# Message passing on 12,500 nodes: two gathered tiles of each block copied by columns, and window sums added up in PSUM

## The chip, the cores and the metric

The kernel runs on one core of a Trainium2 chip. The metric is the time on the device in microseconds, the median of several runs. A core has five engines that run their own instruction streams and meet at semaphores: TensorE (PE, matmuls into PSUM), VectorE (DVE), ScalarE (ACT), GpSimd (POOL, which here issues indirect DMAs) and SyncE (SP, which issues plain DMAs). Each stream is read by a sequencer. The sequencer runs register, wait and branch instructions itself and hands the others over to its engine.

## The reference

For every edge, the features of its source node and its own attributes go through a matmul and a relu; the messages are averaged by destination (`dst` is sorted); a second matmul, two normalisations and two residuals follow.

```python
msg = relu(concat([x[src], edge_attr]) @ W_msg + b_msg)              # 212500 x 128
summed = segment_sum(msg, dst); counts = segment_sum(ones, dst)
mean_msg = summed / maximum(counts, 1)
h = concat([x, mean_msg]) @ W_upd + b_upd                            # 12500 x 128
h = (h - mean(h)) * rsqrt(var(h) + 1e-5) * gamma + beta
out = layernorm(x + relu(h + x))
```

All data are float32, and features are 128 wide.

## The kernel before, in words

**Tiling.** The edges are cut into 104 blocks of 2048, a block into 16 tiles of 128 edges, or 4 groups of 4 tiles. The quarters 0 to 3 of a block (the loop over `s` in each engine's `run_block`) each work on one group. Since `dst` is sorted, a group's destinations lie within a window of 48 nodes. The nodes are cut into tiles of 120.

**Head.** The product y = x @ W_msg[:128] + b is made for all nodes and stored in HBM (`y_products`, `bias_y`). So a message needs only the row y[src] and the product of the edge attributes. Blocks 0 to 2 gather x itself and turn it on TensorE (`early`), since y isn't ready yet. Blocks 3 to 5 have all 16 tiles gathered from y.

**A block in the steady part.** SyncE loads the edge attributes, transposed. GpSimd issues one indirect DMA per tile (line 520), which gathers 128 rows of y into `rows`, a ring of 8 groups; it waits until VectorE has added the group that stood there. Tile 15 of each block isn't gathered. For it the 128 source columns are copied out of x, which stands transposed in SBUF (`acc`), into `turned_x`: 64 by VectorE (line 1000) and 64 by ScalarE (line 436), in each quarter 16 and 16, for the block that follows. Each is an instruction of 4 bytes per partition with the source address in a register, and a TENSOR_LOAD (line 299) fills 16 registers ahead of them, in the same quarter. The list of addresses comes from HBM for every block (`column_list`).

In a quarter, TensorE makes z (edge attributes times W_msg[128:], line 622, and for tile 15 the turned x times W_msg[:128], line 624). VectorE adds the gathered rows (line 1035), ScalarE applies the relu (line 447). TensorE multiplies the messages with a one-hot of the destinations (made by VectorE, line 859), which gives the window's sums (line 630) and counts (line 634) in a PSUM bank. These sums of group g - 1 are made behind z of group g. VectorE adds them into a ring of four segments in SBUF at a register's address (line 872). A segment holds the 120 nodes of a tile and the 48 of the overlap.

**The update.** Block b also updates node tile b - 2. VectorE's part of it is cut in four: the first (quarter 1) carries the overlap of a segment over to the next (line 923), the second (quarter 2) takes TensorE's products (lines 653 to 655) and ends with the moments of the first normalisation, the third (quarter 3) needs ScalarE's square root of them (line 424) and ends with the moments of the second, and the fourth (quarter 3) needs the second square root. In each quarter the update's part stands behind the column copies on VectorE, and the square root stands ahead of the column copies on ScalarE.

**Order.** It is the order in which the code is written, one stream for each engine; nothing is scheduled. Blocks 6 to 101 run in a loop of four blocks. The lines after the loops that test `violation` are a general path for inputs whose groups span more than a window. It doesn't run here.

## Time and profile before

| | us |
|---|---|
| runs | 2003.1, 2006.3, 2012.6; median 2006.28 |
| the profiled execution | 2006.81 |
| its span, first to last instruction | 2005.0 |
| PE / PEld busy | 1594.3 / 1549.3 |
| DVE busy | 1396.6 |
| ACT busy | 946.0 |
| POOL busy | 1501.9 |
| mean granted TensorE clock | 0.612 of full speed |

PEld is TensorE's weight load, which overlaps the matmuls. Register, wait and branch instructions are not counted as busy; where the trace shows them, they stand under the name of the engine's queue (DVEq, ACTq). "issue" names idle time in which an engine waited for nothing that the profile shows.

### The profile page before, as it was taken

How to read it: one execution, taken by the hardware profiler on the slowest of the kernel's cores; microseconds unless marked ns; L12 is line 12 of the kernel's file. 1: busy time of each engine (PE TensorE's matmuls, PEld its weight loads, DVE VectorE, ACT ScalarE, POOL GpSimd, SP SyncE). 2: the span in 40 equal slices, each digit the busy share in tenths (PEclk: the TensorE clock that was granted, in tenths of full speed). 3: DMA queues.
4: the chain of work that ended last, by engine and by line, in shares of the span. 5: the costliest groups of instructions: out<-in, count | busy, mean ns of one | idle time of the engine just before them, and what ended most of it. 6: DMA issues, size and time to landing. Idle time of an engine off the chain costs nothing.

```text
span 2005.0 us, 45381 instructions
## 1 busy us (share of the span) xinstructions
PE 1594.3 (80%) x9490; PEld 1549.3 (77%) x9490; DVE 1396.6 (70%) x9280; ACT 946.0 (47%) x6845; POOL 1501.9 (75%) x1575
## 2 busy tenths in 40 slices
PE   6989767777879777878878779878777887788776
PEld 5879767777878777878878779777777877788776
DVE  4467777767767667767767767667667667767674
ACT  1235555445455454454445444545545544545541
POOL 7777777777777777777777777777777777777773
PEclk8965677766555666555556655556666556556565
DMA  9744344434434334344344344343343343343341
GB/s 295 237 140 124 107 127 126 124 106 127 125 106 127 120 109 126 108 123 126 105 126 124 105 128 122 106 127 123 106 128 122 107 127 109 122 127 115 114 123 42
DMA packets 127598, 250.11 MB, mean 125 GB/s; under 512 B 46056, under 2 KB 85282, under 8 KB 113890
## 3 DMA queue, kind: packets, MB, share of 16 engines
q1 hardware_dynamic: 75337, 141.59, 21.3%
q0 software_dynamic: 50048, 102.60, 19.0%
q10 hardware_dynamic: 1921, 3.43, 0.6%
q14 instruction: 280, 2.29, 0.4%
q8 instruction: 12, 0.20, 0.0%
HBM read 234.43 MB, written 13.06 MB: 123 GB/s over the span
## 4 chain that ended last, share of the span: by engine, by line
POOL 72%; issue 23%; PE 2%; DVE 1%; DMA 1%; ACT 0%; POOLq 0%; SPq 0%; DVEq 0%
POOL rows L520 72%; PE banks L598 1%; DMA acc<-xT 1%; DVE acc L772 0%; DMA y_rows<-acc 0%; PE banks L624 0%; PE banks L622 0%; DMA rows<-y_rows,src_idx 0%; PE banks L609 0%; DVE most L788 0%; DVE least L786 0%; PE banks L653 0%; PE banks L630 0%; ACT rows L419 0%; DVE stats L909 0%
## 5 line engine op out<-in xcount | busy, mean ns | idle before, releaser
L520 POOL DMA_INDIRECT rows<-y_rows,src_idx x1468 | 1406.6, 958 | 447.7 <-issue 447.7
L630 PEld LDWEIGHTS banks<-onehot,msg 128*128 128x128 f32 x3328 | 667.4, 297 | 416.4 <-issue 273.7
L630 PE MATMUL banks<-onehot,msg 128*128 128x48 f32 x3328 | 684.0, 372 | 374.4 <-ACT msg L447 367.6
L622 PE MATMUL banks<-wm,edge_buf 128*128 128x128 f32 x3328 | 756.0, 397 | 0.0
L436 ACT ACTIVATE acc<-acc 128x4 uint8 x6208 | 633.4, 190 | 218.6 <-issue 215.6
L622 PEld LDWEIGHTS banks<-wm,edge_buf 128*128 128x128 f32 x3328 | 659.9, 293 | 0.0
L1000 DVE COPY acc<-acc 128x4 uint8 x6208 | 505.3, 197 | 183.6 <-issue 183.4
L447 ACT ACTIVATE msg<-msg 128x512 f32<-128x512 f32 x416 | 258.9, 622 | 278.0 <-DVE msg L1035 243.4
L1035 DVE TENSOR_TENSOR msg<-banks,rows 128x512 f32<-128x512 f32 x404 | 277.3, 686 | 149.8 <-DMA rows<-y_rows,src_idx 126.6
L424 ACT ACTIVATE stdev<-moments,eps 120x1 f32<-120x1 f32 (+1 forms) x206 | 60.7, 294 | 511.3 <-DVE moments L914 508.1
L859 DVE TENSOR_TENSOR onehot<-iota_f,dst_rel 128x192 f32<-128x192 f32 x416 | 146.4, 352 | 109.9 <-issue 106.1
L634 PEld LDWEIGHTS banks<-onehot,ones 128*128 128x128 bf16 x1664 | 161.1, 150 | 0.0
L634 PE MATMUL banks<-onehot,ones 128*128 128x48 bf16 x1664 | 138.3, 211 | 0.0
L872 DVE TENSOR_TENSOR acc<-acc,banks 128x96 f32 x416 | 103.5, 249 | 19.2 <-PE banks L634 16.2
L653 PE MATMUL banks<-wu,xT_buf 128*120 128x128 f32 x204 | 77.4, 483 | 0.0
L654 PE MATMUL banks<-wu,acc 128*120 128x128 f32 x210 | 66.3, 420 | 0.0
L909 DVE BATCH_NORM_STATS2 stats<-hid 120x6 f32<-120x128 f32 x204 | 60.0, 294 | 7.1
L520 POOL DMA_INDIRECT rows<-y_rows,first_idx x48 | 47.6, 992 | 14.9 <-issue 14.9
L920 DVE RECIPROCAL rstd<-stdev 120x1 f32<-120x1 f32 (+1 forms) x206 | 32.6, 158 | 37.3 <-ACT stdev L424 36.9
L624 PE MATMUL banks<-wm,acc 128*128 128x128 f32 x194 | 56.6, 391 | 0.0
L654 PEld LDWEIGHTS banks<-wu,acc 128*120 128x120 f32 x210 | 56.1, 322 | 0.0
L655 PEld LDWEIGHTS banks<-ident,acc 128*120 128x120 f32 x210 | 56.1, 322 | 0.0
(90 smaller groups left out, 721.4 us busy)
## 6 DMA issues: line engine op xcount, KB each, us to landing
edge_buf<-edgesT SPq DMA_DIRECT2D x104, 1024.0 KB
rows<-y_rows,src_idx POOLq DMA_INDIRECT x1468
acc<-xT SPq DMA_DIRECT2D x25, 256.0 KB, 6.5
y_rows<-acc SPq DMA_DIRECT2D x25, 256.0 KB, 5.2
xT_buf<-xT SPq DMA_DIRECT2D x102, 60.0 KB
x_buf<-x_rows SPq DMA_DIRECT2D x102, 60.0 KB
out<-out_buf SPq DMA_DIRECT2D x102, 60.0 KB
acc<-columns_of_blocks SPq DMA_DIRECT2D x97, 0.5 KB
```

The source lines that it names most:

```text
L436: ins = act.activation(x_bytes[:, 4 * to:4 * to + 4], x_bytes[:, bass.ds(value - COLUMN_BASE, 4)], ACT.Copy)
L447: act.activation(msg[:, s, :], msg[:, s, :], ACT.Relu).then_inc(relu_done, 1)
L520: pool.indirect_dma_start(into[:, j * F:(j + 1) * F], None, table, bass.IndirectOffsetOnAxis(ap=indices[:, tile:tile + 1].bitcast(U32), ax ...
L622: last = pe.matmul(z, edges[:, tile * P:(tile + 1) * P], wm[:, 1, :], start=True, stop=x_cols is None)
L630: pe.matmul(bank_sum, msg[:, s, j * F:(j + 1) * F], hot[:, j, :], start=(first and j == 0), stop=(final and j == GROUP - 1), skip_group_ch ...
L634: last = pe.matmul(bank_count, ones[:, :], hot[:, j, :].bitcast(BF16)[:, 1::2], start=(first and j == 0), stop=(final and j == GROUP - 1), ...
L653: pe.matmul(own, x_t(t), wu[:, 0, :], start=True, stop=True, skip_group_check=True)
L654: pe.matmul(summed, total(t), wu[:, 1, :], start=True, stop=True, skip_group_check=True)
L859: dve.tensor_tensor(onehot[:, s, :, :], iota_f[:, 0:WINDOW].unsqueeze(1).to_broadcast([P, GROUP, WINDOW]), dst_rel[:, b, s, :].unsqueeze(2 ...
L872: dve.tensor_tensor(ring[:, :, bass.ds(base, WINDOW)], ring[:, :, bass.ds(base, WINDOW)], sums[:, s % 2, 0:2 * WINDOW].rearrange("p (a w) ...
L1000: ins = dve.tensor_copy(x_bytes[:, 4 * to:4 * to + 4], x_bytes[:, bass.ds(value - COLUMN_BASE, 4)])
L1035: dve.tensor_tensor(msg[:, s, :], zp[:, s, :], rows[:, slot, :], ALU.add).then_inc(added[slot], 1)
```

## The change

- The last two tiles of a block, 14 and 15, are copied by columns instead of one, so 14 tiles a block are gathered. Of the 256 columns VectorE copies 112 and ScalarE 144: in each quarter two chunks of 14 and two of 18. The registers of a chunk are loaded behind the copies of the chunk before, those of a quarter's first chunk at the end of the quarter before.
- The window sums are no longer added by VectorE. TensorE adds them in PSUM, into one of four banks (4 to 7), at a register's address. Each bank is one segment, set to zero by VectorE in the update's third part. TensorE loads four places (registers) a block. Counts are made on 32 partitions, not 128.
- ScalarE copies the finished segment from its bank to SBUF in quarter 1, behind the relu (`copy_segment`). The update's first part on VectorE waits for that copy and stands in quarter 2 now, ahead of that quarter's sum. Its fourth part moves to quarter 0 of the block that follows. The update's own products go into the bank just copied.
- One one-hot of 16 tiles is made per block instead of four of 4 tiles.
- The list of addresses for the next block but one is waited for in quarter 3, no longer in quarter 0.

The core of the diff (the head's arithmetic for the places and the general path are left out):

```diff
-COLUMN_TILE = TILES - 1
-DVE_COLUMNS = 64
-ACT_COLUMNS = P - DVE_COLUMNS
+BANK = 512
+COLUMN_TILES = 2
+FIRST_COLUMN_TILE = TILES - COLUMN_TILES
+COLUMNS = COLUMN_TILES * P
+DVE_CHUNKS = (14, 14)
+ACT_CHUNKS = (18, 18)
+DVE_COLUMNS = GROUPS * sum(DVE_CHUNKS)
+COUNTED = 32
...
-            def columns(i, half, s):
-
-                slot = 1 - half
-                each = ACT_COLUMNS // GROUPS
-                at = DVE_COLUMNS + s * each
-                values = register_values(mybir.EngineType.Activation, column_at[0:1, slot, at:at + each],
-                                         COLUMN_BASE, COLUMN_BASE + 4 * (n_nodes - 1))
+            def load_columns(slot, at, many):
+                return register_values(mybir.EngineType.Activation, column_at[0:1, slot, at:at + many],
+                                       COLUMN_BASE, COLUMN_BASE + 4 * (n_nodes - 1))
+
+            def copy_columns(slot, at, values):
                 for e, value in enumerate(values):
-                    to = turned_at[slot] + at + e + COLS
+                    to = COLS + slot * COLUMNS + at + e
                     ins = act.activation(x_bytes[:, 4 * to:4 * to + 4], x_bytes[:, bass.ds(value - COLUMN_BASE, 4)],
                                          ACT.Copy)
                 ins.then_inc(act_columns, 1)
 
-            def relu(i, half, updates=True, ahead=False):
+            def copy_segment(i, half, bank, before):
+
                 b = block_of(i, half)
+                act.wait_ge(sums_ready, GROUPS * b)
+                if before:
+                    act.wait_ge(upd_step, STEPS * (b - 3) + 1)
+                act.activation(seg_sums[:, half, :, :].rearrange("p a n -> p (a n)"), banks[:, bank, 0:2 * SEG], ACT.Copy)\
+                   .then_inc(seg_copied, 1)
+
+            def relu(i, half, updates=True, ahead=False, listed=False, bank=None, before=True):
+                b = block_of(i, half)
+                slot = 1 - half
+                at = DVE_COLUMNS
                 if ahead:
-                    act.wait_ge(columns_in[1 - half], 16 * (i + half - LISTED // 2 + 1))
+                    values = load_columns(slot, at, ACT_CHUNKS[0])
...
                 for s in range(GROUPS):
 
+                    if s == GROUPS - 1 and listed:
+                        act.wait_ge(columns_in[half], 16 * (i + 2 - LISTED // 2))
                     act.wait_ge(added[GROUPS * half + s], i + 1)
                     act.activation(msg[:, s, :], msg[:, s, :], ACT.Relu).then_inc(relu_done, 1)
+                    if s == 1 and updates:
+                        copy_segment(i, half, bank, before)
                     if s >= 2 and updates:
                         square_root(b - LAG, s - 2)
                     if ahead:
-                        columns(i, half, s)
+                        for k, many in enumerate(ACT_CHUNKS):
+                            copy_columns(slot, at, values)
+                            at += many
+                            if k + 1 < len(ACT_CHUNKS) or s + 1 < GROUPS:
+                                values = load_columns(slot, at, ACT_CHUNKS[(k + 1) % len(ACT_CHUNKS)])
...
-                        tiles = min(tiles, GROUP - 1)
+                        tiles = min(tiles, GROUP - COLUMN_TILES)
...
 
-            def sum_group(group, s, first=False):
-
-                bank = s % 2
+            def load_places(first, groups):
+
+                return register_values(mybir.EngineType.PE, places[0:1, bass.ds(1 + first, groups)],
+                                       0, (SEGMENTS - 1) * BANK + NT - 1)
+
+            def sum_group(group, s, half, place):
+
                 pe.wait_ge(relu_done, group + 1)
-                pe.wait_ge(onehot_ready, group + 1)
-                if not first:
-
-                    pe.wait_ge(acc_done, group - 1)
-                window_sums(sums[:, bank, 0:WINDOW], sums[:, bank, WINDOW:2 * WINDOW], s, onehot[:, s, :, :])\
-                    .then_inc(sums_ready, 1)
+                for j in range(GROUP):
+                    pe.matmul(seg_places[:, bass.ds(place, WINDOW)], msg[:, s, j * F:(j + 1) * F],
+                              onehot[:, half, GROUP * s + j, :], start=False, stop=(j == GROUP - 1), skip_group_check=True)
+                for j in range(GROUP):
+
+                    last = pe.matmul(seg_places[0:COUNTED, bass.ds(place + SEG, WINDOW)], ones[:, 0:COUNTED],
+                                     onehot[:, half, GROUP * s + j, :].bitcast(BF16)[:, 1::2],
+                                     start=False, stop=(j == GROUP - 1), skip_group_check=True)
+                last.then_inc(sums_ready, 1)
...
+            def make_onehot(i, half, first=False):
...
+                    dve.wait_ge(sums_ready, GROUPS * (b - 1))
+                dve.tensor_tensor(onehot[:, half, :, :],
+                                  iota_f[:, 0:WINDOW].unsqueeze(1).to_broadcast([P, TILES, WINDOW]),
+                                  dst_rel[:, b, :, :].rearrange("p g j -> p (g j)").unsqueeze(2)
+                                  .to_broadcast([P, TILES, WINDOW]), ALU.is_equal).then_inc(onehot_ready, 1)
+
+            def zero_segments(first, past):
+                for k in range(first, past):
+                    dve.memset(segs[:, k, 0:2 * SEG], 0.0).then_inc(seg_zeroed, 1)
...
-                    if len(segs) == 2:
-                        did(dve.memset(ring[:, :, segs[0]], 0.0))
-                    else:
-                        did(dve.nop())
+                    if zeroed is not None:
+                        zero_segments(zeroed, zeroed + 1)
...
+            def load_columns(slot, at, many):
+                return register_values(mybir.EngineType.DVE, column_at[0:1, slot, at:at + many],
+                                       COLUMN_BASE, COLUMN_BASE + 4 * (n_nodes - 1))
+
+            def copy_columns(slot, at, values):
                 for e, value in enumerate(values):
-                    to = turned_at[slot] + at + e + COLS
+                    to = COLS + slot * COLUMNS + at + e
                     ins = dve.tensor_copy(x_bytes[:, 4 * to:4 * to + 4], x_bytes[:, bass.ds(value - COLUMN_BASE, 4)])
                 ins.then_inc(dve_columns, 1)
 
-            def run_block(i, half, early=False, updates=True, stores=True, listed=False, ahead=False, final=False,
-                          seg=None):
+            def add_overflow(onto, seg):
+                return dve.tensor_tensor(onto[:, :, 0:WINDOW], onto[:, :, 0:WINDOW], seg[:, :, NT:SEG], ALU.add)
...
+                    def roll():
+                        dve.wait_ge(seg_copied, b - LAG + 1)
+                        if not before:
+                            return dve.nop()
+                        return add_overflow(seg_sums[:, half, :, :], seg_sums[:, 1 - half, :, :])
+
+                    first, second, third, _ = update_tile(b - LAG, half, bank, roll, stats_ready[2 * half:2 * half + 2], i,
+                                                          zeroed=bank - 4)
+                if updates and before:
+
+                    _, _, _, fourth = update_tile(b - LAG - 1, 1 - half, bank, None,
+                                                  stats_ready[2 * (1 - half):2 * (1 - half) + 2], i + half - 1,
+                                                  done_before=STEPS - 2)
+                at = 0
+                make_onehot(i, half)
+                if ahead:
+                    values = load_columns(slot_next, at, DVE_CHUNKS[0])
                 for s in range(GROUPS):
                     group = GROUPS * b + s
                     slot = GROUPS * half + s
-                    make_onehot(i, half, s)
-                    if s == 1 and updates:
-
-                        dve.wait_ge(acc_done, GROUPS * b)
+                    if s == 2 and updates:
                         first()
+                    if s == GROUPS - 1 and listed:
+                        dve.wait_ge(columns_in[half], 16 * (i + 2 - LISTED // 2))
+
+                    dve.wait_ge(sums_ready, GROUPS * (b - 1) + s + 1)
                     dve.wait_ge(z_ready, group + 1)
...
+                        for k, many in enumerate(DVE_CHUNKS):
+                            copy_columns(slot_next, at, values)
+                            at += many
+                            if k + 1 < len(DVE_CHUNKS) or s + 1 < GROUPS:
+                                values = load_columns(slot_next, at, DVE_CHUNKS[(k + 1) % len(DVE_CHUNKS)])
+                    if s == 0 and updates and before:
+                        if stores:
+
+                            fourth(out_stored[1 - half], 16 * (i + half - 2))
+                        else:
+                            fourth()
                     if s == 2 and updates:
                         if early:
                             dve.wait_ge(consts_in, 16 * 4)
                         second(node_in[half], 32 * i)
                     if s == 3 and updates:
                         third()
```

In the rows below L and a number is a line of the kernel concerned, 128x4 is one column copy and 128x512 a group. ScalarE in the kernel before, from the relu of quarter 1 to the first column copies of quarter 2, in the loop's first block:

```order
L447 ACTIVATE msg<-msg 128x512 [waits added1]
L299 TENSOR_LOAD acc
L436 ACTIVATE acc<-acc 128x4 x16
L447 ACTIVATE msg<-msg 128x512 [waits added2]
L423 ISA
L424 ACTIVATE stdev<-moments,eps 120x1 [waits moments_ready]
L299 TENSOR_LOAD acc
L436 ACTIVATE acc<-acc 128x4 x16
```

ScalarE in the changed kernel, the same place:

```order
L460 ACTIVATE msg<-msg 128x512 [waits added1]
L443 ISA
L445 ISA [waits sums_ready]
L446 ACTIVATE acc<-banks 128x336 [waits upd_step]
L436 ACTIVATE acc<-acc 128x4 x18
L304 TENSOR_LOAD acc
L436 ACTIVATE acc<-acc 128x4 x18
L304 TENSOR_LOAD acc
L460 ACTIVATE msg<-msg 128x512 [waits added2]
L425 ISA
L426 ACTIVATE stdev<-moments,eps 120x1 [waits moments_ready]
L436 ACTIVATE acc<-acc 128x4 x18
```

The copy of the segment (128x336) has come between the relu of quarter 1 and the column copies. A load now stands behind each burst of copies, and two bursts of 18 stand where one of 16 stood. The square root is ahead of its quarter's copies in both.

VectorE in the kernel before, quarter 2 of the loop's first block, up to the start of the update's second part:

```order
L859 TENSOR_TENSOR onehot<-iota_f,dst_rel 128x192
L1018 REGISTER_ALU
L1035 TENSOR_TENSOR msg<-banks,rows 128x512 [waits gathered2,z_ready]
L299 TENSOR_LOAD acc
L1000 COPY acc<-acc 128x4 x16
L872 ISA [waits acc_done,sums_ready]
L872 TENSOR_TENSOR acc<-acc,banks 128x2x48
L940 REGISTER_ALU
L941 TENSOR_TENSOR xbeta<-x_buf,beta_b 120x128 [waits node_in0]
```

VectorE in the changed kernel, the same place:

```order
L1008 TENSOR_TENSOR acc<-acc 128x2x48 [waits seg_copied]
L1040 REGISTER_ALU
L1041 REGISTER_ALU [waits sums_ready]
L1055 TENSOR_TENSOR msg<-banks,rows 128x512 [waits gathered2,z_ready]
L1004 COPY acc<-acc 128x4 x14
L304 TENSOR_LOAD acc
L1004 COPY acc<-acc 128x4 x14
L304 TENSOR_LOAD acc
L948 REGISTER_ALU
L949 TENSOR_TENSOR xbeta<-x_buf,beta_b 120x128 [waits node_in0]
```

The addition of window sums (L872) is gone, and the update's first part (L923 before, L1008 now) has moved from quarter 1 to the head of quarter 2, where it waits for ScalarE's `seg_copied`. Two bursts of 14, each with a load behind it, stand between the sum and the update's second part, where one burst of 16 stood.

## Rows read from the trace of the kernel before

**Rows 1.** The page: busy time by engine, and the chain that ended last.

```profile
PE 1594.3 (80%) x9490; PEld 1549.3 (77%) x9490; DVE 1396.6 (70%) x9280; ACT 946.0 (47%) x6845; POOL 1501.9 (75%) x1575
...
POOL 72%; issue 23%; PE 2%; DVE 1%; DMA 1%; ACT 0%; POOLq 0%; SPq 0%; DVEq 0%
```

**Rows 2.** The gathers' line: duration ns min/median/max, first and last start.

```profile
L520 POOL DMA_INDIRECT rows<-y_rows,src_idx x1468: 941/947/1357, 126.7 to 1979.8; - x184
...
  issue: 476.3, 1561
```

**Rows 3.** ScalarE's column copies, whole run.

```profile
L436 ACT ACTIVATE acc<-acc x6208: 187/189/207, 134.9 to 1955.2; 128x4 uint8 x194
```

**Rows 4.** Who waited for whom: us in total, times, longest.

```profile
ACT stdev L424 <- DVE moments L914: 508.1, 204, 8.2
...
PE banks L630 <- ACT msg L447: 367.6, 172, 6.7
```

**Rows 5.** ScalarE in order of time: start us, us, instruction [idle before].

```profile
1005.59 0.29 ACT L424 ACTIVATE stdev<-moments,eps 120x1 f32<-120x1 f32 x1 [1.87 <-DVE moments L914]
1006.67 1.64 ACT L436 ACTIVATE acc<-acc 128x4 uint8 x16 [0.78 <-issue]
1008.21 0.61 ACT L447 ACTIVATE msg<-msg 128x512 f32<-128x512 f32 x1
1008.95 1.63 ACT L436 ACTIVATE acc<-acc 128x4 uint8 x16
```

**Rows 6.** VectorE in order of time, same block.

```profile
1003.48 0.15 DVE L920 RECIPROCAL rstd<-stdev 120x1 f32<-120x1 f32 x1
...
1005.38 0.18 DVE L914 BATCH_NORM_AGGREGATE moments<-stats 120x2 f32<-120x6 f32 x1
...
1006.12 0.35 DVE L980 TENSOR_SCALAR out_buf<-hid,moments,rstd 120x128 f32<-120x128 f32 x1
...
1009.94 0.25 DVE L923 TENSOR_TENSOR acc<-acc 128x96 f32<-128x96 f32 x1
1010.11 0.68 DVE L1035 TENSOR_TENSOR msg<-banks,rows 128x512 f32<-128x512 f32 x1
1011.18 1.25 DVE L1000 COPY acc<-acc 128x4 uint8 x16 [0.39 <-issue]
...
1018.15 0.28 DVE L941 TENSOR_TENSOR xbeta<-x_buf,beta_b 120x128 f32<-120x128 f32 x1
...
1019.71 0.18 DVE L914 BATCH_NORM_AGGREGATE moments<-stats 120x2 f32<-120x6 f32 x1
1019.93 0.36 DVE L859 TENSOR_TENSOR onehot<-iota_f,dst_rel 128x192 f32<-128x192 f32 x1
```

**Rows 7.** Register loads: whole run, then 1006.2 to 1007.3, then 1007.5 to 1008.5 us.

```profile
L299 DVEq TENSOR_LOAD <-acc x493: 313/1099/1301, 61.7 to 1986.9; - x165
...
L299 DVEq TENSOR_LOAD <-acc x2: 356/749/1142, 1006.3 to 1007.1; - x2
L299 ACTq TENSOR_LOAD <-acc x1: 1021/1021/1021, 1005.6 to 1005.6; - x1
...
L299 ACTq TENSOR_LOAD <-acc x1: 1020/1020/1020, 1007.9 to 1007.9; - x1
```

**Rows 8.** ScalarE's sequencer, line 446, 1007.1 to 1007.5 us.

```profile
L446 ACTq ALU_OP  x1: 35/35/35, 1007.2 to 1007.2; - x1
```

**Rows 9.** VectorE's register instructions ahead of line 872.

```profile
L872 DVEq FUSED_REGOPS  x338: 57/57/57, 302.3 to 1893.9; - x169
```

**Rows 10.** TensorE in order of time, quarters 1 and 2.

```profile
1012.72 1.78 PE L630 MATMUL banks<-onehot,msg 128*128 128x48 f32 x8
...
1014.49 0.76 PE L653 MATMUL banks<-wu,xT_buf 128*120 128x128 f32 x2
...
1015.74 2.06 PE L622 MATMUL banks<-wm,edge_buf 128*128 128x128 f32 x8
```

**Rows 11.** Busy us by engine (x), then granted clock, DMA share, GB/s.

```profile
1000.00:1100.00 100.00, 80.04 (x470) 77.77 (x469) 71.52 (x492) 49.56 (x368) 75.91 (x80) 0.60 0.41 125
```

281 lines of the change are left out of this document (127 added, 154 removed).

## Prediction, made before the changed kernel ran

> **What bounds the kernel now.** I read the page's busy shares and the chain that ended last first [rows 1], then the gathers [rows 2], then the waits [rows 4], and last a stretch of one block on ScalarE, VectorE and TensorE [rows 5, 6, 10]. The chain is GpSimd's for 72% of the span, "issue" for 23%: it goes from one indirect gather to the next. A gather's median is 0.947 us, and 476.3 us of issue over 1561 are 0.305 us each [rows 2], so 1.25 us a gather, and a block has 15 of them: 15 x 1.25 = 18.8 us. The column copies of ScalarE, which recur once a block, give the same period: the first starts at 134.9, the last at 1955.2 us, over 97 blocks [rows 3], so (1955.2 - 134.9) / 97 = 18.8 us. VectorE is 70% busy, TensorE 80%, ScalarE 47% [rows 1]; ScalarE's largest wait is the square root waiting for VectorE's moments, 508.1 us over 204 times or 2.5 us each, TensorE's is the window sums waiting for ScalarE's relu, 367.6 us [rows 4]. So an operation taken from the gathers is worth its 1.25 us a block, until the other engines need longer than the gathers.
>
> **What goes.** One gather per block is dropped in blocks 6 to 103: 98 x 1.25 = 122.5 us off GpSimd, whose period becomes 14 x 1.25 = 17.5 us. VectorE loses four additions of window sums (line 872) and three starts of a one-hot: the four of 0.36 us become one of 768 elements, about 0.95 us by the slope between 192 elements (0.36) and the 512-element sum (0.68) [rows 6]. The ring's memset becomes a PSUM memset of the same 336 elements. The 4-register load of places moves from VectorE (0.36 us) [rows 7] to TensorE.
>
> **What comes.** Instead of 64 + 64 columns a block, VectorE copies 112 and ScalarE 144. A copy is a 4-byte instruction with its address in a register. 16 of them take 1.63 us on ScalarE and 1.25 us on VectorE [rows 5, 6]; less the last one's own 0.19 us [rows 3], taken as 0.17 on VectorE, over 15 steps, that is 0.096 and 0.072 us each. Their addresses are first loaded into registers, by an instruction of the engine's sequencer: 1.02 us for 16 on ScalarE, 1.10 on VectorE, and 0.36 for 4 there [rows 7], so (1.10 - 0.36) / 12 = 0.062 us a register. A load of 18 on ScalarE then is 1.14 us and one of 14 on VectorE 0.98 us, and there are eight of each a block instead of four.
>
> How much of a load is hidden decides. It doesn't wait for the copies queued before it: the ScalarE load at 1007.9 starts while the burst of 1006.67 runs on until 1008.31 [rows 5, 7]. But the sequencer must have handed over every copy first, and then has nothing to hand over for 1.14 us. On ScalarE the load of 1005.6 ends at 1006.62, and the register instruction that stands behind all 16 copies runs at 1007.2 [rows 7, 8]: 0.035 us to hand over one. At that moment six copies had started and ten stood in the queue. More than ten I cannot show, so I take ten as what the queue holds. Ten copies of ScalarE cover 0.96 us less about 0.02, against 1.14 + 0.05 to the first copy after (the load that ended at 1006.62 was followed by a copy at 1006.67): a gap of 0.25 us behind each burst. On VectorE, ten cover 0.72 of 0.98 + 0.05: a gap of 0.31 us behind a burst that follows a sum; behind the second burst only 7.5 copies are left when the fourteenth has been handed over (0.47 us at the same rate), so 0.49 us.
>
> Advanced Engine Details and Errata of the Trainium skill, section Engine Queue Depths, gives ScalarE and VectorE a queue of 8. The trace shows ten behind the sequencer, so it does not bear the 8 out as a total; were it 8, the gaps would be 0.44 and 0.45 us and the time below would come to 2274 us.
>
> **Where they stand in the chain.** Three waits now close a ring between ScalarE and VectorE inside every block. In quarter 2 VectorE's first update step waits for ScalarE's copy of the segment, which stands behind the relu of quarter 1 of the same block, and the 14-copy bursts of quarters 2 and 3 stand ahead of the update's second and third part. ScalarE's square roots wait for the moments of those parts and stand ahead of the 18-copy bursts of their quarters. So neither engine's copies hide behind the other's wait. One turn of the ring is one block:
>
> ScalarE from the second moments to the copied segment: square root 0.29 less its overlap of 0.09, plus 0.03 to be seen, 0.23; the bursts of quarter 3, 36 x 0.096 + 2 x 0.25 = 3.96; relu 0.61 less 0.09 = 0.52; the bursts of quarter 0, 3.96; relu 0.52; the copy of 336 elements, between a copy of 4 (0.19) and a relu of 512 (0.61), 0.46. Together 9.65 us.
>
> VectorE from the copied segment to the second moments: the rolled addition, 0.17 from 1009.94 to 1010.11 [rows 6], and three register or wait instructions of 0.057 us [rows 9], 0.35; the sum of quarter 2, 0.68 less 0.08, its bursts 28 x 0.072 = 2.02, gaps 0.31 + 0.49, instructions 0.15: 3.57; the update's second part, 1018.15 to 1019.89, 1.74; register instructions 0.15; the sum of quarter 3 with its bursts and the one gap (no load stands behind the last burst), 2.93, and 0.10; the third part, 1003.48 to 1005.56, 2.08. Together 10.92 us.
>
> Period: 9.65 + 10.92 = 20.6 us. The rest of VectorE (one-hot, quarters 0 and 1, the update's fourth part of 0.15 + 0.35, and 0.5 for register instructions: 0.95 + 7.14 + 0.5 + 0.5 = 9.1) fits beside ScalarE's 9.65. TensorE stands at 1.2 GHz in most of the middle (granted clock 0.60 of full speed) [rows 11]. There a group's window sums and counts take 1014.49 - 1012.72 = 1.77 us, an update 1015.74 - 1014.49 = 1.25, z of a group 2.06 [rows 10]; between the relu of quarter 1 and the end of z of quarter 3, which now has two tiles with a second product (12 records for 8, so at most 3.1 us), it needs 1.77 + 1.25 + 3.1 = 6.1 us, and VectorE's sum comes 0.46 + 0.35 + 3.57 + 1.74 + 0.15 = 6.3 us after that relu. So TensorE is hidden, by 0.2 us; each tenth beyond goes onto the period. The GpSimd saving is hidden whole: 17.5 us of gathers under 20.6.
>
> **Sum.** The profiled execution took 2006.81 us, 0.5 over the median of the runs, so no correction. 97 blocks copy columns: 97 x (20.6 - 18.8) = +174.6. The last two blocks copy none, have their rows already, and are paced by TensorE at about 17 us rather than by the gathers at 18.8: -4. 2006.8 + 174.6 - 4 = 2177 us. The head (blocks 0 to 4, the y products) stays.
>
> Bounds of what the trace doesn't show. Were the queue as deep as one likes, ScalarE's gap would be 18 x 0.035 + 1.19 - 1.73 = 0.09, VectorE's first gaps 0 and the second 0.40: ring 19.2, time 2042. With room for eight: 21.6, time 2274. A TensorE matmul with its output at a register address and the load of 4 places before each block's matmuls are not in the trace: from a gain of nothing to one VectorE copy's 0.07 us on each of a group's 12 weight loads and 12 matmuls of window sums. I take nothing, as a copy with a register address is handed over in 0.035 us and 8 matmuls of z last 2.06; the upper end is rival (c). Narrower count products (32 rows of output) can give back at most a part of the sums' 1.77 us, off the chain. The PSUM memset is taken at the SBUF memset's price, inside the third part's 2.08 us; 0.1 more or less would be 10 us of time.
>
> **Rivals.** (a) *The gathers stay the bound*, faster: 2006.8 - 122.5 = 1884 us. For it: the chain is GpSimd's today, and ScalarE is busy for only 47%. Against: the ring would have to fit into 17.5 us, and its copies, sums, relus and update steps take 20.57 - 1.0 - 1.11 = 18.5 without any gap. It decides only if the ring isn't closed as I read it, that is if the segment is copied well before VectorE asks and the moments are ready when ScalarE arrives.
> (b) *Register loads are hidden*: ring 18.5 us, 2006.8 - 97 x 0.34 - 4 = 1970 us, and up to no change with the small instructions. Against: a load cannot start before the copies are handed over.
> (c) *TensorE becomes part of the ring*: at 1.2 GHz with 0.07 us more on each of the 24 register-addressed instructions after the relu of quarter 1, 1.7 us of which 0.2 are covered: ring 22.1, 2006.8 + 97 x 3.3 - 4 = 2323 us. For it: 80% busy, and waits for ScalarE's relu are its largest.
>
> **How the numbers follow.** The ring as computed, 2042 to 2274: 0.70. (a) 0.10, (b) 0.06, (c) 0.12, other 0.02. Forecast 2177, the likeliest. 2010 to 2300 holds the first case, a sixth of (b) and, (c)'s own time being the end of its costs, three quarters of (c): 0.80. A change under 0.5% (10 us) can't be told from none here. Faster by more than that: (a), most of (b), half of the rest, 0.15. Within 0.5%: 0.04. Slower: 0.81.
>
> **What would show it.** GpSimd no longer leads the chain and idles about 3 us a block, waiting for VectorE's sums; its gathers stay at 0.95 us. Bursts of 18 and 14 stand with gaps named "issue" of about 0.25 and 0.3 to 0.5 us. ScalarE's square roots still wait for moments, about 1 us each, and VectorE's rolled addition or the sum behind it waits for the segment copy, about 0.5 us. Period 20.6 between like instructions. Wrong would be: gathers back to back at 1.25 us throughout (a); bursts that touch (b); or VectorE's sums waiting for z products in quarter 3 (c).

## The result, and the profile of the changed kernel

The changed kernel took 3272.39 us (median of 4 runs, 3269.68 to 3272.78), the kernel before 2004.7 us (4 runs, 2000.77 to 2012.57) on the same chip: 1.631 times the time, interval 1.626 to 1.636. The forecast was 2177 us, its range ended at 2300. The direction was right and the size wrong by 1095 us. The lines of the page that answer to [rows 1 to 3]: busy us, share and instructions by engine; the chain that ended last, by engine and by line; then the costliest groups, with the idle time before them behind the bar.

```profile
PE 1888.9 (58%) x9686; PEld 1715.1 (52%) x9687; DVE 1732.5 (53%) x13212; ACT 1730.4 (53%) x14707; POOL 1388.8 (42%) x1478
...
issue 43%; ACT 35%; DVE 15%; PE 3%; ACTq 3%; DVEq 1%; DMA 0%; SPq 0%
ACT acc L436 30%; DVE acc L1004 7%; ACTq L304 3%; ACT msg L460 2%; DVE msg L1055 2%; ACT stdev L426 2%; ACT acc L446 1%; DVE hid L957 1%; DVE stats L930 1%; PE banks L643 1%; PE banks L668 1%; DVE hid L952 1%; DVE moments L935 1%; PE banks 
...
L541 POOL DMA_INDIRECT rows<-y_rows,src_idx x1371 | 1293.1, 943 | 1796.4 <-DVE msg L1055 1494.2
L436 ACT ACTIVATE acc<-acc 128x4 uint8 x13968 | 1410.8, 190 | 1099.2 <-issue 1098.2
...
L1004 DVE COPY acc<-acc 128x4 uint8 x10864 | 951.5, 185 | 861.3 <-issue 861.2
```

No engine is busier than 58% of the span. GpSimd, 72% of the chain before [rows 1], has left it; 43% of the chain is "issue", time in which an engine waits for nothing that the profile shows. 1098.2 us of it stand ahead of ScalarE's column copies and 861.2 us ahead of VectorE's. The copies themselves cost what they did (190 ns a record, 189 before [rows 3]), and so do the gathers (943 ns).

Who waited for whom (us in total, times, longest), beside [rows 4]:

```profile
POOL rows L541 <- DVE msg L1055: 1494.2, 384, 9.8
...
ACT acc L436 <- issue: 1098.2, 388, 3.0
DVE acc L1004 <- issue: 861.2, 388, 2.4
...
DVE acc L1008 <- ACT acc L446: 226.3, 100, 2.8
ACT msg L460 <- issue: 223.7, 387, 3.3
ACT stdev L426 <- DVE moments L935: 102.8, 109, 8.3
```

ScalarE waits 102.8 us in all for VectorE's moments; 1098.2 + 223.7 us of its idle time are "issue", ahead of copies and relus that stand behind a register load. Its column copies run from 136.4 to 3228.3 us, 97 blocks of 31.9 us each. One quarter on ScalarE in order of time (start, length, instruction, idle before), then three single register loads of the same stretch, the first and third ScalarE's, the second VectorE's (duration min/median/max, first and last start):

```profile
1500.68 0.63 ACT L460 ACTIVATE msg<-msg 128x512 f32<-128x512 f32 x1 [0.45 <-issue]
1501.21 0.28 ACT L426 ACTIVATE stdev<-moments,eps 120x1 f32<-120x1 f32 x1
1501.40 1.81 ACT L436 ACTIVATE acc<-acc 128x4 uint8 x18
1506.01 1.82 ACT L436 ACTIVATE acc<-acc 128x4 uint8 x18 [2.80 <-issue]
1508.29 0.63 ACT L460 ACTIVATE msg<-msg 128x512 f32<-128x512 f32 x1 [0.45 <-issue]
...
L304 ACTq TENSOR_LOAD <-acc x1: 3875/3875/3875, 1502.1 to 1502.1; - x1
...
L304 DVEq TENSOR_LOAD <-acc x1: 3182/3182/3182, 1503.3 to 1503.3; - x1
...
L304 ACTq TENSOR_LOAD <-acc x1: 1463/1463/1463, 1506.7 to 1506.7; - x1
```

The burst of 18 that starts at 1501.40 ends at 1503.21. The load behind it starts at 1502.1 and lasts 3.88 us; the next burst starts at 1506.01, as soon as it is over. The load at 1506.7, also of 18 registers, lasts 1.46 us and leaves 0.45 us. VectorE's load of 14 lasts 3.18 us. I had forecast 1.14 and 0.98 us. Along the run the two lengths alternate: 3.88 and 1.46 on ScalarE, 3.18 and 1.31 on VectorE. The code has one difference between them: a chunk is 72 bytes on ScalarE, 56 on VectorE, so every second one begins 8 bytes past a multiple of 16.

### The profile page after: what moved, and what is told of

Its sections match the earlier page's. It is cut to its first block, busy times and chain, and to the rows that moved or that the text cites. A ratio compares the mean times of both kernels' runs of the same rounds, so it can differ in the third digit from the quotient of the medians.

```text
span 3270.9 us, 57644 instructions
## 1 busy us (share of the span) xinstructions
PE 1888.9 (58%) x9686; PEld 1715.1 (52%) x9687; DVE 1732.5 (53%) x13212; ACT 1730.4 (53%) x14707; POOL 1388.8 (42%) x1478
## 4 chain that ended last, share of the span: by engine, by line
issue 43%; ACT 35%; DVE 15%; PE 3%; ACTq 3%; DVEq 1%; DMA 0%; SPq 0%
ACT acc L436 30%; DVE acc L1004 7%; ACTq L304 3%; ACT msg L460 2%; DVE msg L1055 2%; ACT stdev L426 2%; ACT acc L446 1%; DVE hid L957 1%; DVE stats L930 1%; PE banks L643 1%; PE banks L668 1%; DVE hid L952 1%; DVE moments L935 1%; PE banks L619 1%; DVE inv L954 1%
## 5 line engine op out<-in xcount | busy, mean ns | idle before, releaser
L541 POOL DMA_INDIRECT rows<-y_rows,src_idx x1371 | 1293.1, 943 | 1796.4 <-DVE msg L1055 1494.2
L436 ACT ACTIVATE acc<-acc 128x4 uint8 x13968 | 1410.8, 190 | 1099.2 <-issue 1098.2
L668 PE MATMUL banks<-acc,msg 128*128 128x48 f32 x3328 | 737.6, 390 | 1344.1 <-ACT msg L460 1343.5
L668 PEld LDWEIGHTS banks<-acc,msg 128*128 128x128 f32 x3328 | 678.7, 302 | 1452.5 <-issue 1452.4
L1004 DVE COPY acc<-acc 128x4 uint8 x10864 | 951.5, 185 | 861.3 <-issue 861.2
L643 PE MATMUL banks<-wm,edge_buf 128*128 128x128 f32 x3328 | 837.4, 421 | 1.8 <-DVE acc L1091 1.0
L460 ACT ACTIVATE msg<-msg 128x512 f32<-128x512 f32 x416 | 261.7, 629 | 284.9 <-issue 223.7
L1008 DVE TENSOR_TENSOR acc<-acc 128x96 f32<-128x96 f32 x104 | 27.0, 260 | 227.0 <-ACT acc L446 226.3
L672 PE MATMUL banks<-acc,ones 128*32 128x48 bf16 x1664 | 139.3, 213 | 0.0
L898 DVE TENSOR_TENSOR acc<-iota_f,dst_rel 128x768 f32<-128x768 f32 x104 | 99.8, 960 | 72.3 <-issue 47.5
L426 ACT ACTIVATE stdev<-moments,eps 120x1 f32<-120x1 f32 (+1 forms) x206 | 59.2, 287 | 102.8 <-DVE moments L935 102.8
L672 PEld LDWEIGHTS banks<-acc,ones 128*32 128x32 bf16 x1664 | 83.9, 110 | 35.2
L645 PEld LDWEIGHTS banks<-wm,acc 128*128 128x128 f32 x388 | 101.1, 318 | 0.0
```

The source lines that it names most:

```text
L426: act.activation(stdev[0:NT, which, 0:tiles], moments[0:NT, which, 0:tiles, 1], ACT.Sqrt, bias=eps[0:NT, :])\
L436: ins = act.activation(x_bytes[:, 4 * to:4 * to + 4], x_bytes[:, bass.ds(value - COLUMN_BASE, 4)], ACT.Copy)
L460: act.activation(msg[:, s, :], msg[:, s, :], ACT.Relu).then_inc(relu_done, 1)
L541: pool.indirect_dma_start(into[:, j * F:(j + 1) * F], None, table, bass.IndirectOffsetOnAxis(ap=indices[:, tile:tile + 1].bitcast(U32), ax ...
L643: last = pe.matmul(z, edges[:, tile * P:(tile + 1) * P], wm[:, 1, :], start=True, stop=x_cols is None)
L645: last = pe.matmul(z, x_cols, wm[:, 0, :], start=False, stop=True)
```

## The experiments

**Theory A**: a load that begins on a multiple of 16 bytes takes four registers at a time and what is left over singly; one that begins elsewhere takes all of them singly. **Theory B**: the place in the order decides. The slow load is the one behind a quarter's first burst, which fills a second set of registers while copies that use the first set are still queued. The count of registers alone can't be it, as loads of 18 took both lengths.

### Chunks on multiples of 16 bytes

```diff
-DVE_CHUNKS = (14, 14)
-ACT_CHUNKS = (18, 18)
+DVE_CHUNKS = (12, 16)
+ACT_CHUNKS = (16, 20)
```

> The changed kernel with chunks of 12 and 16 on VectorE and 16 and 20 on ScalarE in place of 14, 14 and 18, 18. In the changed kernel's trace the register loads alternate: ScalarE 1.46 and 3.88 us, VectorE 1.31 and 3.18 us; the slow ones begin 8 bytes past a multiple of 16. Theory A, the start address: a load that starts at a multiple of 16 bytes brings four registers at a time (0.23 us on ScalarE, 0.25 on VectorE) and what is left over one by one (0.22 to 0.23), and one that starts elsewhere brings all one by one (18 x 0.216 = 3.88, 14 x 0.227 = 3.18). Then the loads here are 1.02 and 1.25 us on ScalarE, 0.85 and 1.10 on VectorE, the ring of the prediction holds at 20.6 us a block, and the time is 2177 us (2100 to 2250). Theory B, the place in the order: the second load of each quarter is slow because it fills a second set of registers while copies with the first are queued. Then each second load stays near 3 to 4 us and the time near 3270 us.

2245.65 us (4 runs, 2240.05 to 2248.53), 1.125 times the kernel before on that chip (1.122 to 1.127; before: 1996.38). The same number of copies, loads and registers, and 1027 us less; the time stands at the upper end of theory A's range. The chain by engine; loads of the stretch 1500 to 1523 us; the waits of the whole run; ScalarE in quarter 3 and at the loop's turn:

```profile
PE 42%; ACT 26%; DVE 20%; issue 8%; ACTq 2%; DVEq 1%; DMA 1%; SPq 0%
...
L304 ACTq TENSOR_LOAD <-acc x9: 1001/1245/1261, 1498.8 to 1522.3; - x9
L304 DVEq TENSOR_LOAD <-acc x9: 843/1097/1196, 1499.4 to 1522.9; - x9
...
POOL rows L541 <- DVE msg L1055: 372.0, 92, 6.8
ACT stdev L426 <- DVE moments L935: 254.0, 204, 8.3
...
DVE acc L1008 <- ACT acc L446: 96.6, 100, 1.5
DVE msg L1055 <- PE banks L645: 81.8, 96, 1.3
ACT acc L436 <- issue: 75.4, 388, 0.3
...
ACT msg L460 <- issue: 63.6, 24, 2.9
...
1509.80 0.29 ACT L426 ACTIVATE stdev<-moments,eps 120x1 f32<-120x1 f32 x1 [1.39 <-DVE moments L935]
1510.01 1.62 ACT L436 ACTIVATE acc<-acc 128x4 uint8 x16
1511.81 2.01 ACT L436 ACTIVATE acc<-acc 128x4 uint8 x20 [0.18 <-issue]
1516.65 0.63 ACT L460 ACTIVATE msg<-msg 128x512 f32<-128x512 f32 x1 [2.83 <-issue]
```

The longest of these loads, 20 registers, takes 1.26 us. The "issue" ahead of ScalarE's copies falls from 1098.2 to 75.4 us. The period is (2195.5 - 133.0) / 97 = 21.3 us, and the square roots wait 254.0 / 204 = 1.2 us each (1.39 at 1509.80), as the ring of the forecast has it. But the chain now is TensorE's for 42%.

### The same chunks, the list padded

The chunks of 14 and 18 stay, but the list is spread in SBUF so that each begins on a multiple of 16 bytes (strides of 16 and 20 words, one transfer for each engine's part):

```diff
-                return register_values(mybir.EngineType.Activation, column_at[0:1, slot, at:at + many],
+                place = ACT_AT + (at - DVE_COLUMNS) // 18 * ACT_PAD
+                return register_values(mybir.EngineType.Activation, column_at[0:1, slot, place:place + many],
```

> The changed kernel with its chunks of 14 and 18 kept, but the list of addresses laid out so that each chunk starts at a multiple of 16 bytes (strides of 16 and 20 elements). Theory A: every load is 1.46 us on ScalarE and 1.31 us on VectorE, the two left over still brought one by one; gaps 0.57 us behind each ScalarE burst and 0.65 to 0.8 behind VectorE's, ring 22.9 us, time near 2400 us. Theory B: slow second loads as before, 3270 us.

2406.03 us (one run; theory A gave about 2400). All loads now have the shorter length; those of 100 us:

```profile
L308 ACTq TENSOR_LOAD <-acc x36: 1454/1465/1481, 1299.9 to 1399.9; - x36
L308 DVEq TENSOR_LOAD <-acc x35: 1307/1316/1465, 1302.2 to 1398.7; - x35
```

The order of loads and copies is that of the changed kernel, so it is the start address and not the place in the order: B falls. Of the 1268 us by which the changed kernel was slower, some 860 come from the eight bytes (3272.39 - 2406.03, from two chips whose kernels before differ by 8 us). The padded list also comes in two transfers instead of one.

### The kernel before with its list moved

Only where the list lies in SBUF is changed: in one run VectorE's part begins 8 bytes past a multiple of 16 and ScalarE's on one; in the other VectorE's begins 4 bytes past and ScalarE's 8.

```diff
-        column_at = carve(2 * P).bitcast(I32).rearrange("p (a n) -> p a n", a=2)
+        column_at = carve(2 * (P + 16)).bitcast(I32).rearrange("p (a n) -> p a n", a=2)
...
-                values = register_values(mybir.EngineType.DVE, column_at[0:1, slot, at:at + each],
+                values = register_values(mybir.EngineType.DVE, column_at[0:1, slot, 2 + at:2 + at + each],
```

> The kernel before with its list moved: VectorE's part starts 8 bytes past a multiple of 16, ScalarE's 272 bytes in, a multiple of 16. Theory A: VectorE's loads of 16 registers take 16 x 0.227 = 3.6 us in place of 1.10, ScalarE's stay at 1.02; VectorE's block grows by 4 x 2.5 = 10 us to about 26.6 and the time to about 2760 us. Theory B: both stay at 1.1 and 1.0 us, time 2005 us.

> The kernel before with its column list moved in SBUF so that VectorE's loads of 16 registers begin 4 bytes past a multiple of 16 and ScalarE's 8 bytes past one; nothing else. Theory A (a load that begins off a multiple of 16 bytes takes its registers one by one): VectorE 3.6 us a load and ScalarE 3.5 us, both, and 2950 us or more (over the 2779.08 us where VectorE's alone were shifted). Rival A2 (the odd registers up to the next multiple are taken one by one and the rest by fours): VectorE 3 + 3 x 4 + 1 registers, some 1.8 us, ScalarE 2 + 3 x 4 + 2, some 1.7 us, and 2200 to 2400 us.

2779.08 us and 2785.24 us (one run each; before: 1996.38 and 2004.19). Loads of 16 registers in the first run, then in the second:

```profile
L299 DVEq TENSOR_LOAD <-acc x6: 368/3602/3615, 1003.4 to 1032.3; - x6
L299 ACTq TENSOR_LOAD <-acc x4: 1012/1022/1023, 1010.5 to 1032.0; - x4
...
L299 DVEq TENSOR_LOAD <-acc x37: 354/3605/3720, 1001.6 to 1196.8; - x37
L299 ACTq TENSOR_LOAD <-acc x29: 3411/3452/3564, 1008.4 to 1196.5; - x29
```

In the first kernel VectorE's 16 take 3.60 us and ScalarE's, aligned, 1.02, where both took 1.0 to 1.1 [rows 7]. 4 bytes off are as bad as 8 (A2 falls). A kernel that the gathers bound becomes 39% slower by two words of padding (theory A gave about 2760 us). The second expectation (2950 us or more) missed on the time: ScalarE's loads grew from 1.02 to 3.45 us and the ratio to the kernel before stayed 1.39. I take it that ScalarE had that much slack beside a VectorE that lost 2.5 us a load; no run here shows it by itself.

### Is it the ring? Two ways to open it

With aligned loads the forecast's ring should set the period. The first kernel puts VectorE's `third()` ahead of its copies of quarter 3, the second puts ScalarE's square roots behind the copies of their quarter. (The texts below call the latter the order of the kernel before; that is wrong, the order rows ahead of the prediction show the root ahead in both kernels. It is a new order.)

```diff
+                    if s == 3 and updates:
+                        third()
                     if ahead:
                         for k, many in enumerate(DVE_CHUNKS):
...
-                    if s == 3 and updates:
-                        third()
```

> The kernel after with chunks of 12 and 16 (VectorE) and 16 and 20 (ScalarE), all beginning on a multiple of 16 bytes, as in the run with aligned chunks (2245.65 us, 21.3 us a block), and VectorE's third part of the update (from the first reciprocal to the second moments) put ahead of its column copies of the last quarter, not behind them. Theory R (the ring of the forecast sets the period: square root 1, ScalarE's copies of quarters 3 and 0, segment copy, roll, VectorE's copies of quarters 2 and 3, moments 1): the burst of quarter 3 on VectorE, 2.93 us with its gap, leaves the ring, which falls to 17 to 18 us; the next limits are what either engine has to do in a block (ScalarE 17.5 busy + 1.5 of gaps, VectorE 16.3 + 2.6, + 0.7 of the pause at each turn of the loop), so 19.5 us a block and 2080 us (2020 to 2140); the wait of the second square root for the moments is gone. Rival S (each engine's own sum and the pauses set 21.3 already, the order within a quarter is free): 2245 us within 15.

> The same aligned chunks (12, 16 and 16, 20), and ScalarE's square roots put back behind the column copies of their quarter, as they stood in the kernel before: one of the three parts of the change undone. Theory R: the wait for moments 1 no longer stands ahead of the copies of quarter 3, so these 3.96 us leave the ring; VectorE's third part finds square root 0 done by the time it has made its own copies of quarter 3. The next longest way round goes from the roll over VectorE's quarters 2 and 3, the one-hot and the message of quarter 0 to ScalarE's copies of quarter 0 and the segment copy, 18 to 19 us; with the engines' own sums 19.5 us a block, 2080 us (2020 to 2150). Rival S (the order within a quarter is free): 2245 us. Rival T (square roots ahead of the copies are worth something here too, since VectorE waits for them): above 2260 us.

2139.86 us (1.068 of before, 1.066 to 1.070) and 2098.98 us (1.048, 1.046 to 1.050), against 2245.65. The square root's waits in the two, and the second's chain by engine:

```profile
ACT stdev L426 <- DVE moments L935: 162.0, 109, 8.1
...
ACT stdev L426 <- DVE moments L935: 29.0, 12, 8.3
...
DVE 63%; issue 16%; PE 14%; DVEq 5%; ACT 1%; DMA 1%; SPq 0%
```

No operation was added or taken, so the order is worth 106 and 147 us (the ratio falls from 1.125 by 0.056 and 0.077): S and T fall. Both times lie in the ranges given, but 60 and 19 us above the middle, at 20.2 and 19.8 us a block. In the first, 109 of the 204 waits are left (those of quarter 2), and in the second 12. What sets the 19.8 us of the second is VectorE for 63% of the chain.

### More and smaller chunks, an even split

```diff
-DVE_CHUNKS = (14, 14)
-ACT_CHUNKS = (18, 18)
+DVE_CHUNKS = (8, 12, 12)
+ACT_CHUNKS = (12, 12, 8)
```

with `third()` ahead as above.

> The kernel after with 32 column copies on either engine in a quarter (VectorE 28 before, ScalarE 36), in chunks of 8, 12, 12 (VectorE) and 12, 12, 8 (ScalarE), each on a multiple of 16 bytes, and VectorE's third part ahead of its copies of the last quarter. By the loads measured a load of 8 or 12 registers takes 0.6 or 0.85 us on VectorE and 0.56 or 0.79 on ScalarE, of which ten queued copies hide 0.72 and 0.96: gaps of 0.1 to 0.2 us on VectorE and none on ScalarE, so ScalarE comes to 15.9 + 0.7 and VectorE to 17.5 + 1.2 + 0.7 us a block. Theory R: about 19 us a block, 2030 us (1970 to 2080): about the kernel before. Rival S: not under 2150 us, as 24 instead of 16 loads a block cost what the smaller gaps bring.

2169.1 us (1.084, 1.081 to 1.087): slower than the split of 28 and 36, and outside the range. Busy us of each engine in 500 us, with instructions, then clock, DMA share and GB/s:

```profile
1000.00:1500.00 500.00, 415.65 (x2198) 387.15 (x2197) 423.48 (x3645) 371.98 (x3264) 323.27 (x342) 0.58 0.35 106
...
1000.00:1500.00 500.00, 423.59 (x2243) 389.47 (x2242) 403.39 (x3321) 430.14 (x3739) 329.92 (x348) 0.58 0.35 107
```

ScalarE's gaps vanished, but VectorE, which also has the sums, the one-hot and the update, is at 85%, against 81% in the kernel of the section above (second line), and ScalarE at 74%. The block takes 20.5 us. I had put VectorE at 17.5 us of work, 1.2 of gaps and 0.7 of pause, and the trace has 17.4, 1.3 and 0.6; the other 1.1 us a block are idle times of VectorE that the sum left out, most of them too short to be listed one by one. Against the split of 28 and 36, sixteen more copies and four more loads a block added 1.1 us of work to VectorE (16.3 before), and its gaps behind loads stayed at 1.3.

### One column tile

```diff
-COLUMN_TILES = 2
-DVE_CHUNKS = (14, 14)
-ACT_CHUNKS = (18, 18)
+COLUMN_TILES = 1
+DVE_CHUNKS = (16,)
+ACT_CHUNKS = (16,)
```

> The changed kernel with one column tile instead of two (one chunk of 16 a quarter on each engine, loaded a quarter ahead; 15 gathers a block): all the rest of the change alone. Both theories: loads of 16 at 1.0 and 1.1 us; the ring is 20.6 less 2 x 20 ScalarE copies (3.8), 2 x 12 VectorE copies (1.7) and four gaps (1.2), 13.9 us, under the gathers' 18.8: time 2005 us within 0.5%. If it is slower by more, the PSUM sums or the moved waits cost by themselves.

> The kernel after with one column tile a block and chunks of 16 on either engine (2010.34 us, 0.6% over the kernel before on the same chip) and the square roots put back behind the copies of their quarter: what is left of the change is the group sums added at register addresses alone. If the 0.6% is the square roots': the time of the kernel before within 0.2%. If it is the group sums' (their register loads on TensorE, three memsets of a bank on VectorE): 0.6% over it again.

2010.34 us (1.0060, 1.0043 to 1.0077) and, with the square roots behind, 2008.4 us (1.0052, 1.0036 to 1.0069). That is a little over what the first expectation allowed (2005 us within 0.5%), and the second of the two cases of the other. So the group sums in PSUM and the new order of the update cost 0.5 to 0.6%, and the roots' place costs nothing while the gathers set the pace. The gathers go at nearly the same rate, 1468 from 129.7 to 1987.2 us and from 126.7 to 1979.8 before [rows 2]: 3.0 us are lost ahead of the first of them and 4.4 between the first and the last. What causes them isn't settled.

### Two tiles in every other block

If the gathers are the bound at 15 a block and the engines at 14, 14.5 lies between. Blocks of even number get two column tiles, the others one; the root stands behind, then ahead.

```diff
+TILES_OF = (2, 1)
+DVE_OF = (DVE_CHUNKS, (8, 8))
+ACT_OF = (ACT_CHUNKS, (8, 8))
...
-                        tiles = min(tiles, GROUP - COLUMN_TILES)
+                        tiles = min(tiles, GROUP - TILES_OF[b % 2])
```

> Every other block gets two column tiles, the others one, so 14.5 gathers a block on average; the two-tile blocks' 256 columns are copied in chunks of 12, 16 (VectorE) and 16, 20 (ScalarE), the one-tile blocks' 128 in chunks of 8, 8 on either engine, all on multiples of 16 bytes; square roots behind the copies, as in the kernel before; group sums as in the kernel after. Theory G (in the kernel before the gathers set the period, 1.265 us each with what stands between them, and engine work is cheap as long as two blocks together stay under two blocks' gathers): 29 gathers are 36.7 us; VectorE and ScalarE in a pair of blocks have 19.8 (the period with square roots behind and aligned chunks) and about 15.9 (48 copies of .081 fewer), 35.7; so 18.35 us a block against 18.8, and 1950 us (1925 to 1975), some 2.5% under the kernel before. Rival D (a two-tile block does not borrow from the slack of its neighbour): (19.8 + 18.8) / 2 = 19.3 a block, 2050 us.

> The same alternating kernel with the square roots ahead of the copies of their quarter, as in the kernel after. Theory R (the square root ahead puts the 3.96 us of ScalarE's quarter-3 copies into the ring with VectorE's moments): in the two-tile copies' blocks the ring asks 21.3 us instead of 19.8, in the others less than 18.8; a pair comes to 21.3 + 16.5 = 37.8, so 18.9 a block and 2005 us (1960 to 2030), slower than with the square roots behind by 20 us or more. Rival F (the order of the square roots is worth nothing while the gathers set the pace): the same as the run with them behind, within 8 us.

1961.01 us (5 runs, 1951.12 to 1963.59), 0.979 of the kernel before (0.977 to 0.981), and 2048.68 us (1.025, 1.023 to 1.027). The first beats both kernels; theory G had given 2.5% and it is 2.1. D falls. Its gathers on the page, and what GpSimd waited for in either:

```profile
L547 POOL DMA_INDIRECT rows<-y_rows,src_idx x1419 | 1362.6, 960 | 432.5 <-issue 432.5
...
POOL rows L547 <- issue: 459.8, 1498, 3.6
...
POOL rows L547 <- issue: 437.7, 1436, 0.3
...
POOL rows L547 <- DVE msg L1063: 100.9, 61, 3.3
```

In the first, GpSimd has no wait for another engine: 1419 gathers one behind the other, 1.265 us each with what stands between them, 14.5 a block. With the root ahead, theory R's case, GpSimd waits 100.9 us for VectorE's sums, and the kernel is 88 us slower. F falls; the size missed, as the time lies 19 us above theory R's range. The slack of a one-tile block is used up by its neighbour only as long as the ring stays open.

## Why the prediction was wrong

**The step that failed** is the price of a register load: "(1.10 - 0.36) / 12 = 0.062 us a register. A load of 18 on ScalarE then is 1.14 us and one of 14 on VectorE 0.98 us". The slope came from loads of 4 and 16 registers that all began on multiples of 16 bytes [rows 7], and is right there: by it a load of 20 would be 1.27 us on ScalarE, and the aligned ones measured 1.25. Off such a multiple a register costs 3.45 / 16 = 0.216 us on ScalarE and 3.60 / 16 = 0.225 on VectorE, and 18 and 14 of them 3.88 and 3.18. My bounds varied the queue's depth between eight and endless, and never the load's own length, though neither 14 nor 18 stood in any row. The prediction took a straight line through two points of one kind for the two new ones.

The Trainium skill, page Runtime: NRT & Kernel Launch, section Instruction fetch mechanics, states that this instruction, which it describes as loading registers from HBM, takes about 200 ns a register even in bulk. The loads here come from SBUF. The trace agrees with the figure for loads off a multiple of 16 bytes (216 and 225 ns) and not for those on one (62 ns). There the measurement decides. Had I worked it out as a rival, 18 registers on ScalarE at 0.2 us would have been 3.6 us, an estimate near the slow half.

**The rest of the sum holds up with the right price, but another wait closes the ring.** The forecast's gap is load + 0.05 - 0.94: 2.99 us behind a slow load and 0.57 behind a fast one, so the two bursts of a quarter with their gaps are 36 x 0.096 + 3.56 = 7.0 us on ScalarE. VectorE's gaps become 2.51 and 0.82. ScalarE's own steps then are 0.46 + 2 x 0.23 + 4 x (7.0 + 0.52) = 31.0 us a block, and the ring of the forecast, through the second square root, 31.4. A third way round is longer. It runs through the first square root, in quarter 2: from there ScalarE has three pairs of bursts, three relus, the second root and the copy of the segment, 23.5 us; then VectorE has the rolled addition, quarter 2 and the update's second part, 0.35 + 6.1 + 1.74 = 8.2. Together 31.7 us, and 2006.8 + 97 x (31.7 - 18.8) - 4 = 3254 us, 0.6% under what was measured. ScalarE in the changed kernel:

```profile
1493.60 0.29 ACT L426 ACTIVATE stdev<-moments,eps 120x1 f32<-120x1 f32 x1 [0.55 <-DVE moments L935]
...
1516.28 0.43 ACT L446 ACTIVATE acc<-banks 128x336 f32<-128x336 f32 x1
...
1524.76 0.29 ACT L426 ACTIVATE stdev<-moments,eps 120x1 f32<-120x1 f32 x1 [0.69 <-DVE moments L935]
```

From one first root to the next it is 31.2 us, 23.1 of them up to the copied segment. The second root, at 1501.21 above, doesn't wait: the 102.8 us fall on 109 roots, not on all 204. With the pause of 0.7 us a block that is told below, this makes the 31.9 measured. The sum's 31.7 is 0.5 us too much for the ring and leaves the pause out, so that it comes within 0.6% is partly luck. With aligned chunks and the forecast's gaps this third way would be 20.0 us, under the 20.6.

Point by point:

- *One gather less, hidden*: right. 1371 gathers of 0.943 us, and GpSimd waits 1494.2 us for VectorE's sums (forecast 3 us a block, measured 15.4; with aligned chunks 372.0 / 97 = 3.8).
- *Copies of 0.096 us on ScalarE*: right, 18 in 1.81 us.
- *The queue*: nearly right. The gaps in the rows are load + 0.05 - 1.13, - 1.06 and - 1.12 us after loads of 3.88, 1.46 and 1.25 us. A row's gap begins at the end of the last copy's record of 0.19 us, the forecast's 0.096 us after that copy's start, so in its terms the queue covers 1.0 us and not 0.94. By these rows it held (1.06 - 0.19) / 0.096 + 1 = 10 to (1.13 - 0.19) / 0.096 + 1 = 11 copies, the one just starting included, and not eight.
- *The ring, 20.6 us*: right where the loads allow it. Aligned chunks gave 21.3, with 254.0 us of square roots waiting (forecast about 1 us each, measured 1.2), and two edits that only reorder opened it. With the loads aligned the change is still 12.5% slower (8.5% were forecast), so the direction was no luck. In the changed kernel itself the ring closes at the first square root, which the forecast didn't follow.
- *TensorE hidden by 0.2 us, rival (c)*: missed. With aligned chunks VectorE waits 81.8 us for z of quarter 3 (line 645), 0.84 a block, and 42% of the chain is TensorE's. So at the right price of the loads TensorE stands in the ring, as (c) has it, for about half of the 22.1 - 20.6 = 1.5 us I gave it. (c)'s price of register-addressed instructions doesn't show, though. Rows of one block of that run, and the next block's segment copy:

```profile
1504.71 0.69 DVE L1055 TENSOR_TENSOR msg<-banks,rows 128x512 f32<-128x512 f32 x1 [0.98 <-PE banks L645]
...
1498.24 1.94 PE L668 MATMUL banks<-acc,msg 128*128 128x48 f32 x8 [0.16 <-ACT msg L460]
...
1503.94 0.63 PE L645 MATMUL banks<-wm,acc 128*128 128x128 f32 x2
...
1498.01 0.43 ACT L446 ACTIVATE acc<-banks 128x336 f32<-128x336 f32 x1
...
1521.48 0.43 ACT L446 ACTIVATE acc<-banks 128x336 f32<-128x336 f32 x1
```

z ends at 1504.57, 6.1 us after the copied segment (1498.44), where 6.1 - 0.46 = 5.6 was forecast, and VectorE is ready at 1503.73, 5.3 us after it and not 5.8. Either makes about half of the wait. TensorE's work from the sums at 1498.24 to the end of z is 6.3 us, 0.2 over the forecast; 24 instructions at 0.07 us more each would have been 1.7.

- *Not in the sum*: the pause at each turn of the loop, 2.83 us ahead of ScalarE's relu at 1516.65, 63.6 us in 24 of them, 0.7 us a block. In the block shown, VectorE's leg from the copied segment to the second root at 1509.80 is 11.3 us with its wait of 0.98, and 10.3 without it (forecast 10.92); ScalarE's from there to the next copied segment, at 1521.91, is 9.3 us without the pause (forecast 9.65). So 20.6 + 0.84 + 0.7, less 0.9 for these shorter legs, is 21.2 of the 21.3 measured.
- *The last two blocks, -4 us*: their pace of about 17 us stands in no row of the forecast. From the last column copy to the end of the span it is 42.6 us (3270.9 - 3228.3) against 49.8 before (2005.0 - 1955.2), so -7.
- *Rival (a)* was nearest to what one could win, not with this change: the engines need 19.8 us a block for 256 columns in the best order tried, so 14 gathers (17.7 us at 1.265) can't show.

## What to carry to other kernels

Before a load of several registers is moved or resized, work out the byte offset of every one: on a multiple of 16 bytes it costs 0.06 us a register here, off it 0.22. Split lists into multiples of four words, or pad them. When work moves from the engine that bounds to two that wait for each other, count the ring of their waits, and give each block only as much as evens them out: with aligned chunks and the roots behind the copies, two column tiles in every other block and one in the rest won 2.1%, and two in every block lost 4.8%.

## What the runs showed of the hardware

- Register loads (TENSOR_LOAD from SBUF) that begin on a multiple of 16 bytes, counted from the start of the tile: 4, 8, 12 and 16 registers take 0.36, 0.59, 0.85 and 1.10 us on VectorE, and 8, 12, 16 and 20 take 0.54, 0.78, 1.02 and 1.25 us on ScalarE. Each four more cost 0.23 to 0.26 us. Two left over add 0.22 to 0.23 us each (14 on VectorE: 1.31, 18 on ScalarE: 1.46). Starts 4 or 8 bytes past such a multiple: 0.216 to 0.227 us for every register.
- At a turn of the loop (four blocks) ScalarE stands idle for 2.8 us ahead of the relu at 1516.65. The row below is VectorE's sum, which this relu waits for.

```profile
1514.12 0.69 DVE L1055 TENSOR_TENSOR msg<-banks,rows 128x512 f32<-128x512 f32 x1 [0.27 <-issue]
```

For the last 1.8 us, after that sum's end at 1514.81, the records show nothing to wait for. The Trainium skill, Runtime: NRT & Kernel Launch, section Instruction fetch mechanics, has it that a taken branch to a target outside the two pages held stalls until the target page is fetched; the pause agrees with that, and no run here tested it.
